# Retrieval with two dense chunks of five token tiles and six gathered tiles, with one-hots made on ScalarE inside the turns

### What does this kernel compute?

```python
q = (x @ Wq).reshape(b, t, H, 2, DK)
sim1 = jnp.einsum('bthd,hkd->bthk', q1, keys[:, :, 0, :])
sim2 = jnp.einsum('bthd,hkd->bthk', q2, keys[:, :, 1, :])
s1, i1 = jax.lax.top_k(sim1, K)
s2, i2 = jax.lax.top_k(sim2, K)
all_scores = (s1[..., :, None] + s2[..., None, :]).reshape(b, t, H, K * K)
all_indices = (i1[..., :, None] * NK + i2[..., None, :]).reshape(b, t, H, K * K)
final_scores, pk_idx = jax.lax.top_k(all_scores, K)
final_indices = jnp.take_along_axis(all_indices, pk_idx, axis=-1)
w_down = e_down[final_indices]
w_up = e_up[final_indices]
hidden = jax.nn.silu(jnp.einsum('btd,bthkd->bthk', x, w_down))
hidden = hidden * jax.nn.relu(final_scores)
out = jnp.einsum('bthk,bthkd->btd', hidden, w_up)
```

### Which lines change?

The dense part takes 10 tiles in two chunks of five; six tiles are gathered, 192 row pairs in place of 160. A chunk has 640 columns, more than one PSUM bank, so each expert block goes in two column units of 380 and 260. A step of `G` has 20 tokens (5 groups) in place of 16, 32 steps in the head and 32 in the turns of the first chunk. A turn is one expert block. The raw tiles `ed` and `eu` and the tile `at` have one buffer each, `gu` four, and `xc` holds half of a chunk. Inside the turns the one-hots are made by ScalarE as relu(1 - |second - column|), where VectorE compared before; the one-hots of the head stay on VectorE. The query projection no longer regroups tokens in the matmul's operand; the copy out of PSUM does it. The diff, cut to its core:

```diff
-NG = 5
-CHUNKS = ((0, 3), (3, 7), (7, 11))
+NG = 6
+CHUNKS = ((0, 5), (5, 10))
...
-                                     rhs=queries[:, c, h * P:(h + 1) * P].rearrange("p (s a g) -> p a s g", s=8, a=4),
+                                     rhs=queries[:, c, h * P:(h + 1) * P],
...
-            act.activation(qT[h][:, :, :], q_ps[h], ACT.Copy).then_inc(qT_ready, 1)
+            act.activation(qT[h][:, :, :].rearrange("p n (a l) -> p n a l", a=4), q_ps[h].rearrange("p n (l a) -> p n a l", a=4), ACT.Copy).then_inc(qT_ready, 1)
...
-    NQ, CH = 3, 512
-    TG, S, SG, LAG, ND = NT - NG, 32, 8, 12, 5
+    NQ, CH, CUT = 2, 5 * P, 380
+    TG, S, SG, LAG, ND, NW = NT - NG, 32, 8, 12, 5, 4
     NU = NG * S
     tiles = [b - a for a, b in CHUNKS]
     begun = [a for a, b in CHUNKS]
     EB = A["L3_ffn_e_down"].shape[0]
-    NP = EB // 2
-    GR = CH // 4 // EB
-    NO = TG * P // (4 * GR)
-    N0 = tiles[0] * P // (4 * GR)
+    GR = 5
+    TS = 4 * GR
+    NS = CH // TS
+    NB = NQ * EB
+    columns = (slice(0, CUT), slice(CUT, CH))
+    unit_tiles = (range(0, 2), range(2, 5))
...
+    G = ph.sb("G", [P, EB, NS, TS])
+    xc, xh, xl = ph.sb("xc", [P, 2, CH]), ph.sb("xh", [P, DC, CH], F32R), ph.sb("xl", [P, DC, CH], F32R)
+    ed, edh, edl = ph.sb("ed", [P, DC, P]), two("edh", [P, DC, P], F32R), two("edl", [P, DC, P], F32R)
+    eu, euh, eul = ph.sb("eu", [P, D]), two("euh", [P, D], F32R), two("eul", [P, D], F32R)
+    atl, ath = two("atl", [P, CH], F32R), two("ath", [P, CH], F32R)
+    at, oh2, oh1 = ph.sb("at", [P, CH]), ph.sb("oh2", [P, GR, P]), ph.sb("oh1", [P, GR, P])
...
+    xs = [ph.sb("xs", [P, D]), spare]
+    gd, gu = ph.sb("gd", [P, ND, D]), ph.sb("gu", [P, NW, D])
+    small = (oh2[:, :, :], at[:, :].rearrange("p (g n) -> p g n", g=GR))
+    large = (oh1[:, :, :], gd[:, :, :].rearrange("p k c -> p (k c)")[:, 0:CH].rearrange("p (g n) -> p g n", g=GR))
...
+    o_ps = ph.ps("o_ps", [P, 5, D])
+    hB = ph.ps("hB", [P, D])
+    hA = ph.ps("hA", [P, 2 * D])
+    h_ps = (hA[:, 0:CUT], hB[:, 0:CH - CUT])
+    g_ps = [hA[:, 2 * D - CH:2 * D].rearrange("p (g n) -> p g n", g=GR),
+            o_ps[:, :, :].rearrange("p a c -> p (a c)")[:, 0:CH].rearrange("p (g n) -> p g n", g=GR)]
...
+    for n in range(NB):
+        c = 3 + (n >= EB and n % 8 in (2, 4, 6))
+        pairs_in.append(range(u, min(u + c, NU + LAG)))
+        u = pairs_in[-1].stop
...
+        def load_down(n):
+            sp.wait_ge(edl_ready, n)
+            sp.dma_start(ed[:, :, :], A["L3_ffn_e_down"][bass.ds(n % EB, 1)].rearrange("e p c k -> p (e c) k")).then_inc(ed_in, 16)
+
+        def load_up(n):
+            sp.wait_ge(eul_ready, n)
+            sp.dma_start(eu[:, :], A["L3_ffn_e_up"][bass.ds(n % EB, 1)].rearrange("e p c -> p (e c)")).then_inc(eu_in, 16)
+
+        def load_x(q, k):
+            if 2 * q + k:
+                sp.wait_ge(xl_ready, DC * q + 2 * k)
+            sp.dma_start(xc[:, :, :], xT_dram[q][:, 2 * k:2 * k + 2, :]).then_inc(xc_in, 16)
+
+        sp.dma_start(eu[:, :], A["L3_ffn_e_up"][0]).then_inc(eu_in, 16)
+        sp.dma_start(ed[:, :, :], A["L3_ffn_e_down"][0]).then_inc(ed_in, 16)
+        load_x(0, 0)
+        load_down(1)
+        load_x(0, 1)
+        load_x(1, 0)
+        with sp.Fori(1, EB) as n:
+            load_up(n)
+            load_down(n + 1)
...
+        def weigh(s, silus):
+            pe.wait_ge(sl_ready[0], silus)
+            pe.wait_ge(oh_near, s - NS + 1)
+            pe.wait_ge(oh1_ready, s + 1)
+            for g in range(GR):
+                last = pe.matmul(g_ps[0][:, g, :], lhsT=oh2[:, g, :], rhs=oh1[:, g, :], start=True, stop=True)
+            last.then_inc(g_ready, 1)
...
+        def hidden(n, h, u, pieces=None):
+            if u == 0:
+                pe.wait_ge(edl_ready, n + 1)
+            for c in range(DC):
+                if pieces is not None:
+                    pe.wait_ge(xl_ready, pieces + c + 1)
+                for m, (w, x) in enumerate(((edh, xh), (edh, xl), (edl, xh))):
+                    last = pe.matmul(h_ps[u], lhsT=w[h][:, c, :], rhs=x[:, c, columns[u]],
+                                     start=(c == 0 and m == 0), stop=(c == DC - 1 and m == 2))
+            last.then_inc(h_ready[u], 1)
+
+        def add_up(n, h, u, closing=False):
+            if u == 0:
+                pe.wait_ge(eul_ready, n + 1)
+            pe.wait_ge(atl_ready[u], n + 1)
+            for a in unit_tiles[u]:
+                for w, x in ((ath, euh), (ath, eul), (atl, euh)):
+                    last = pe.matmul(o_ps[:, a, :], lhsT=w[h][:, a * P:(a + 1) * P], rhs=x[h][:, :], start=False, stop=False)
+                if closing:
+                    pe.matmul(o_ps[:, a, :], lhsT=zero[:, :], rhs=zero[:, 0:1].to_broadcast([P, D]), start=False, stop=True).then_inc(summed, 1)
+            if u:
+                last.then_inc(used, 1)
...
+        def turn(n, h, q, first=False):
+            pe.wait_ge(sl_ready[0], n + 1)
+            if q == 0:
+                pe.wait_ge(G_ready, n + NS)
+            hidden(n + 1, 1 - h, 0)
+            if first:
+                if q:
+                    pe.wait_ge(y_ready, begun[q])
+                begin()
+            add_up(n, h, 0)
+            if q == 0:
+                weigh(n + NS, n + 2)
+            pe.wait_ge(sl_ready[1], n + 1)
+            hidden(n + 1, 1 - h, 1)
+            add_up(n, h, 1)
...
+        def keep(s):
+            act.wait_ge(g_ready, s + 1)
+            Gs = (G[:, :, s, :] if s < NS else G[:, s - NS, :, :]).rearrange("p e (g a) -> p g a e", a=4)
+            act.activation(Gs, g_ps[s % 2 if s < NS else 0].rearrange("p g (a e) -> p g a e", a=4), ACT.Copy).then_inc(G_ready, 1)
+
+        def spread(s):
+            act.wait_ge(cmp_ready, s // 2 + 1)
+            if s >= 2:
+                act.wait_ge(g_ready, s if s > NS else s - 1)
+            gs = slice(s % 2 * GR, s % 2 * GR + GR)
+            for a in range(2 if s < NS else 4):
+                rows_ = slice(a * EB, (a + 1) * EB)
+                last = act.activation(large[s % 2 if s < NS else 0][rows_, :, rows_], cmp1[s // 2 % 2][rows_, gs, :], ACT.Copy)
+            last.then_inc(oh1_ready, 1)
+
+        def distances(s):
+            for g in range(GR):
+                last = act.activation(oh2[:, g, :], io[:, :], ACT.Abs, scale=-1.0, bias=second[:, s * GR + g:s * GR + g + 1])
+            last.then_inc(far, 1)
+
+        def near(s):
+            act.wait_ge(far, s - NS + 1)
+            act.activation(oh2[:, :, :], oh2[:, :, :], ACT.Relu, scale=-1.0, bias=ones[:, 0:1]).then_inc(oh_near, 1)
...
+        def turn(n):
+            silu(n, 0)
+            if n:
+                up_high(n)
+            high(n, 0)
+            if n < NB - 1:
+                down_high(n + 1)
+            hidden_units(n)
+            if 0 < n < EB:
+                keep(NS + n - 1)
+            if n < EB:
+                distances(NS + n)
+            silu(n, 1)
+            if n < EB:
+                spread(NS + n)
+                near(NS + n)
+            high(n, 1)
...
+        def turn(n):
+            js, m = pairs_in[n], (NS + n) // 2 + 1
+            building = n % 2 == 0 and m < NS
+            weight(n, 0)
+            if n:
+                up_low(n)
             gathered(js[:1])
-            low(n + 1, 1, cols)
-            if k == NP - 1 and q < NQ - 1:
-                split_x(q + 1)
-            m = (n + N0) // 2 + 2
-            if more:
-                one_hot(n + N0 + 2, 0)
-            if 2 * m < NO:
-                mark(m, m % 2, head=m < HM + 2)
-            if ahead:
-                down_low(n + 3, 1)
-            if 2 * m < NO:
-                put_weights(m, m % 2)
+            low(n, 0)
+            if n < NB - 1:
+                down_low(n + 1)
+            if building:
+                mark(m)
             gathered(js[1:2])
-            if more:
-                one_hot(n + N0 + 3, 1)
-            if ahead:
-                up_low(n + 2, 0)
+            if building:
+                put_weights(m)
+            weight(n, 1)
             gathered(js[2:])
-
-        dve.wait_ge(io_made, 1)
-        mark(0, 0, again=False)
-        mark(1, 1, again=False)
-        for m in range(2):
-            put_weights(m, m)
-        for h in range(2):
-            one_hot(h, h)
-        mark(2, 0)
-        up_low(0, 0)
-        put_weights(2, 0)
-        down_low(0, 0)
-        for h in range(2):
-            one_hot(2 + h, h)
-        mark(3, 1)
-        down_low(1, 1)
-        put_weights(3, 1)
-        split_x(0)
-        with dve.Fori(2, N0 // 4 + 1) as i:
-            for d in range(2):
-                mark(2 * i + d, d)
-                one_hot(4 * i + 2 * d - 4, 0)
-                put_weights(2 * i + d, d)
-                one_hot(4 * i + 2 * d - 3, 1)
-        for h in range(2):
-            one_hot(N0 + h, h)
-        for q in range(NQ):
-            dve.wait_ge(G_ready, min(N0 + q * EB, NO) + 2)
-            for k in range(NP):
```

(229 more changed lines are left out.)

226 lines of the change are left out of this document (67 added, 159 removed).

### Where does the old version spend its time?

The page is one execution under the profiler, slowest core; times in us unless marked ns, Lnnn a source line. Parts: engine busy times, 40 slices in busy tenths (PEclk is TensorE's granted clock), DMA queues, the critical chain, the costliest instruction groups (busy, mean ns, idle before and its releaser), DMA issues. The chain is left out here.

```text
span 1650.8 us, 23200 instructions
## 1 busy us (share of the span) xinstructions
PE 1351.9 (82%) x6614; PEld 1012.2 (61%) x6614; DVE 1395.2 (85%) x2938; ACT 852.0 (52%) x1719; POOL 549.7 (33%) x653
## 2 busy tenths in 40 slices
PE   4899369886999677466764894699999999998999
PEld 2455234445788543344632784589887888877877
DVE  5999869875887698799479899779999999987877
ACT  4488646652333162776525442666665565543433
POOL 0000035543110000000006243456666666666552
PEclk9999779997999866698785998799999999999999
DMA  6230010000000040355300010278887988888874
GB/s 227 95 131 14 18 66 1 0 0 1 1 1 0 4 153 0 115 191 168 94 1 0 20 52 1 64 212 236 256 259 229 278 253 249 250 239 256 248 239 164
DMA packets 92659, 197.48 MB, mean 120 GB/s; under 512 B 16104, under 2 KB 25960, under 8 KB 91808
## 3 DMA queue, kind: packets, MB, share of 16 engines
q0 software_dynamic: 26912, 89.94, 19.5%
q1 hardware_dynamic: 65664, 106.61, 19.3%
HBM read 181.04 MB, written 15.47 MB: 119 GB/s over the span
## 5 line engine op out<-in xcount | busy, mean ns | idle before, releaser
L2584 POOL DMA_INDIRECT L3f_gd<-rows,idx x160 | 177.3, 1108 | 141.6 <-DVE L3f_gd L2857 105.8
L2584 POOL DMA_INDIRECT L3f_gu<-in_L_ffn_e_up,idx x160 | 165.2, 1032 | 70.2 <-issue 46.3
L2664 PE MATMUL L3f_o_ps<-L3f_euh,L3f_ath 128*128 128x512 f32 x352 | 143.8, 409 | 15.0 <-DVE L3f_atl L2835 12.2
L2655 PE MATMUL L3f_h_ps<-L3f_xh,L3f_edh 128*128 128x512 f32 (+1 forms) x384 | 145.8, 380 | 0.0
L2655 PE MATMUL L3f_h_ps<-L3f_xl,L3f_edh 128*128 128x512 f32 (+1 forms) x384 | 142.8, 372 | 0.0
L2655 PE MATMUL L3f_h_ps<-L3f_xh,L3f_edl 128*128 128x512 f32 (+1 forms) x384 | 142.7, 372 | 0.0
L2664 PE MATMUL L3f_o_ps<-L3f_euh,L3f_atl 128*128 128x512 f32 x352 | 139.2, 395 | 0.0
L2664 PE MATMUL L3f_o_ps<-L3f_eul,L3f_ath 128*128 128x512 f32 x352 | 139.0, 395 | 0.0
L2640 PE MATMUL L3f_g_ps<-L3f_oh 128*128 128x128 f32 x704 | 97.0, 284 | 35.6 <-POOL L3f_oh L2601 28.7
L2871 DVE SCALAR_TENSOR_TENSOR X<-L3f_gu,L3f_coef,X 128x512 f32<-128x512 f32 x160 | 119.2, 745 | 1.0
L2640 PEld LDWEIGHTS L3f_g_ps<-L3f_oh 128*128 128x128 f32 x704 | 93.2, 198 | 43.0 <-issue 37.7
(11 more groups left out here) (591 smaller groups left out, 3696.3 us busy)
## 6 DMA issues: line engine op xcount, KB each, us to landing
L3f_eu<-in_L_ffn_e_up SPq DMA_DIRECT2D x96, 256.0 KB
L3f_ed<-in_L_ffn_e_down SPq DMA_DIRECT2D x96, 256.0 KB
L2x_ed<-in_L_ffn_e_down SPq DMA_DIRECT2D x32, 256.0 KB, 3.3
rows<-L2x_eo SPq DMA_DIRECT2D x32, 256.0 KB, 2.4
wgu<-in_L_ffn_w_gate_upT SPq DMA_DIRECT2D x4, 1408.0 KB, 7.6
X<-in_x SPq DMA_DIRECT2D x4, 1024.0 KB, 10.2
L0x_V<-in_ctxT SPq DMA_DIRECT2D x8, 512.0 KB, 4.3
L1f_C<-in_ctx SPq DMA_DIRECT2D x2, 2048.0 KB, 12.7
```

What stands on the lines that cost most here:

```text
L2584: pool.indirect_dma_start(buf[j % ND][:, :], None, table, bass.IndirectOffsetOnAxis(ap=idx[:, j:j + 1], axis=0)).then_inc(sem[j % ND], 16)
L2655: last = pe.matmul(h_ps[h][:, 0:cols], lhsT=w[h][:, c, :], rhs=x[:, c, 0:cols], start=(c == 0 and m == 0), stop=(c == DC - 1 and m == 2))
L2664: last = pe.matmul(o_ps[a][:, :], lhsT=w[h][:, a * P:(a + 1) * P], rhs=x[h][:, :], start=False, stop=False)
```

### How long did it take before?

| | |
|---|---|
| median of 3 runs | 1649.69 us |
| profiled execution, its own time | 1652.5 us |
| its span in the trace | 1650.8 us |
| mean granted TensorE clock | 0.909 |
| PE busy | 1351.9 us (82%) |
| DVE busy | 1395.2 us (85%) |
| ACT busy | 852.0 us (52%) |
| POOL busy | 549.7 us (33%) |

### What was predicted before the run?

TensorE and VectorE together were taken to bound the retrieval stage. 1038 + 53 head + 502 floor + 38 stalls + 6 seam = 1637 us, less about 4 is 1633, rounded down to 1628; range 1600 to 1662.

### Faster or slower?

New time over old: 1.0588, so slower.

The changed kernel takes 1746.7 us (median of 10 runs, 1741.39 to 1753.82); the kernel before took 1649.5 us beside it (10 runs). The ratio is 1.0588, with a 95% interval of 1.0564 to 1.0613: 97 us slower. The profiled execution spans 1745.9 us, against 1650.8.

The account below looks back on a forecast made before the run.

Parts of the forecast that it names:

- the 546 us predicted for the chunks: Both chunks of the retrieval stage: a floor of 502 us, plus 38 us of stalls and 6 us for the chunk seam.
- Removed work of VectorE: Retrieval stage: one-hots leaving save 34 us, fewer split passes 44 us, 32 more gathered rows add 46; net about 32 less.
- TensorE's time: Turns of the chunks: an expert block costs TensorE 7.0 us, 8.1 with the weighing of the first chunk; 484 us in all.
- the weighing: First chunk: extra TensorE work in each expert block, which raises the block from 7.0 to 8.1 us.
- The head: Start of the retrieval stage: 32 steps instead of 24, each a quarter larger, about 53 us instead of 32.
- Stalls and transfers: Both chunks: stalls of 0.6 us a block, 38 us, and 6 us of seam; transfers grow to about 141 MB.
- a floor of 502 us: Both chunks: 32 blocks at TensorE's 8.1 us plus 32 at VectorE's 7.6 us, against some 577 us before.
- the way to the other side: Loads in the chunks: if transfers cannot exceed 254 GB/s where 270 is needed, single-buffered loads stall every block; about 1665 us.

### Why was the prediction wrong?

Predicted were 1628 us (1600 to 1662), and faster with a chance of 0.68; measured were 1746.7 us, 97 us slower than before.

**The main cause, the step left out: GpSimd's indirect DMAs.** The prediction summed TensorE and VectorE and counted the gathers only as work of VectorE and as bytes. It put nothing for their number: the change raises it from 320 to 384 and shortens the stage that has to hold them. With the 192 gathers of up rows replaced by plain DMAs of the same bytes from SyncE (which leaves out the choice of the up rows), the kernel took 1631.0 us in place of 1746.7; with 192 indirect DMAs of 32-byte rows, which nobody reads, put back beside them, 1765.9 us. So the loss hangs on how many indirect DMAs GpSimd issues and not on their bytes. The old kernel gained only 23 us from the same replacement.

**How it reached the other engines.** The trace shows two ways. The first is GpSimd's rate. Each indirect DMA costs it 1.37 us (1.10 busy, the rest gap). The second chunk has 195 of them, 267 of its 313 us, where it took 248 us with plain loads; VectorE, whose order is fixed, waited 32.7 us there for up rows, and TensorE waits behind it. The first chunk has 188, 257 us, less than the 266 us that it took with plain loads, and VectorE waited 1.6 us for rows; yet it lost 51 us. So the rate is not the whole. The second way is idle time of ScalarE that no named event ends: 34 us in the first chunk and 31 in the second, none with plain loads. With the thin indirect DMAs VectorE waited under 6 us for rows, these stops were 144 us, and the loss was 135 us. The stops thus come with dense issue on GpSimd, and in sum they are larger than the waits for late rows: 65 against 34 us in the changed kernel, 144 against 6 with the thin ones. These are sums of waits and not a division of the 116 us.

A stop also costs clock. After the one of 7.85 us shown below, TensorE had been idle for 5.9 us and was granted the lower of its two levels, 1.2 GHz (0.50), for the next 3 us:

```profile
1599.50:1602.50 3.00, 2.87 (x9) 2.88 (x10) 3.00 (x9) 0.42 (x1) 2.56 (x2) 0.50 0.75 198
```

Its matmuls of 380 columns started 0.32 us apart there, in place of 0.17. In the two chunks the same matmuls kept TensorE busy for 281 and 253 us at a mean granted clock of 0.93 and 0.92, and for 260 and 230 us at 0.99 and 0.97 with plain loads.

Pieces for it stood in the old profile: 177.3 and 165.2 us busy for 160 gathers each, and 82 us of gaps, 1.33 us each. Times 384/320 that is 509 us, 93% of the 546 us predicted for the chunks. The old kernel, with 424 us of it in 577, had GpSimd waiting 130 us for VectorE, and three stops of ScalarE of 3.7 to 6.1 us.

**Removed work of VectorE, right.** About 32 us less were forecast; its busy time in the stage fell from 542 to 508 us. In the second chunk a turn takes 7.75 us with plain loads, with VectorE busy for 230 of 248 us, against 7.6 forecast.

**TensorE's time, near.** 8.1 us a turn in the first chunk were forecast, 8.3 measured with plain loads, and TensorE busy 260 of 266 us there. The forecast had taken 1.1 us for the weighing, what four groups cost in the old trace (1.05 us); a step now has five, 1.3 us by the same row, which gives the 8.3.

**The head, mis-sized.** 32 steps were put at 53 us; they take 76, 2.4 us a step against 1.4 before. No engine is full in it by far: with ScalarE's copy cut from 1.43 to 0.70 us the head still took 72 us, with ScalarE at 45 of 72, VectorE at 41, TensorE at 45. What is left is waiting of the engines for one another, as far as the busy times tell; which hand-over takes it was not tried.

**Stalls and transfers.** 0.6 us a turn were forecast for stalls, 44 us with the seam, on a floor of 502 us, and the way to the other side was seen in bandwidth, at 1665 us. With plain loads the chunks took 514 us, so stalls and seam were 12 us. That this kernel's 1631.0 us lie so near the 1628 forecast is luck: the head took 23 us more and the chunks 32 us less than forecast. Bandwidth was not the limit: 285 GB/s passed in the second chunk with plain loads, 226 with gathers. Single raw buffers cost little: ScalarE waited for the two tables' loads about 10 us in the whole changed kernel.

**What the change is worth without the issue limit.** With the up rows loaded plainly in both, old and new took 1634.9 and 1631.0 us, the same within their intervals. The chunks went from some 557 to 514 us, the head from 33 to 76: what the turns gave, the head took.

**What stays open.** How GpSimd's issue would stop ScalarE, no run shows. The waits of ScalarE in the changed kernel, by what ended them ("remote" is a releaser that the trace cannot name; total, times, longest):

```profile
ACT L3f_at L2750 <- remote: 58.5, 18, 9.3
...
ACT L3f_G L2761 <- remote: 6.7, 2, 5.1
```

These waits of ScalarE are 29 us in the old kernel and 65 in the new one, 130 in the new one with the faster copy into `G` alone, 177 with the one-hots on VectorE as well, 144 with the thin indirect DMAs, and none in the three kernels with the up rows loaded plainly and no thin DMAs. They do not follow the total time (1746.7, 1756.0, 1750.2 and 1765.9 us), so their sum cannot simply be taken off. The longest stand ahead of a silu whose inputs are there: in the following stop the matmuls of its input had ended at 1587.8 us.

```profile
1592.13 0.95 POOL L2602 DMA_INDIRECT L3f_gd<-rows,idx  x1 [0.30 <-issue]
1593.38 0.95 POOL L2602 DMA_INDIRECT L3f_gu<-in_L_ffn_e_up,idx  x1 [0.30 <-issue]
1595.50 0.49 ACT L2750 ACTIVATE L3f_at<-L3f_hA 128x380 f32<-128x380 f32 x1 [7.85 <-remote]
...
1598.11 1.22 POOL L2602 DMA_INDIRECT L3f_gd<-rows,idx  x1 [3.78 <-DVE L3f_gd L2897]
```

All 12 stops over 2.5 us in the changed kernel lie where GpSimd issues with gaps of 0.3 us. Eight of them end 1.0 to 2.2 us after an issue that is followed by a pause of 2.9 to 3.9 us, as here: GpSimd pauses because VectorE, held up by ScalarE, frees no buffer, and shortly after that ScalarE goes on. The other four end within an issue or right behind one. How the 116 us divide between late rows, stops and clock is not settled.

### What carries over to other kernels?

Count instructions on the engine that issues indirect DMAs as you count matmuls: number times duration plus gap, against the length of the stage and of each chunk. An engine at 33% of the span can cost time where its work is packed into one stage. Leave it slack: here the first chunk lost 51 us with GpSimd's issues at 257 of its 317 us. To see what a gather costs apart from its bytes, replace it by a plain load of the same size from a queue with room, and then put a thin gather beside it.

By the Trainium skill, page "DMA: Bandwidth & Descriptors", section "SWDGE vs HWDGE vs iDMA", DMAs of GpSimd have their descriptors computed in software on that engine, and those of SyncE get them from hardware. The runs agree as far as they go: with the 192 up rows loaded by SyncE the kernel was 116 us faster, at the same bytes.

### What did the runs show of the hardware?

- An indirect DMA of 128 rows occupies GpSimd for 1.08 us at 32 bytes a row and 1.09 at 2048, with a gap of about 0.3 us to the next.
- A ScalarE copy of 128x640 elements from PSUM took 1.43 us on average when neighbouring writes lay 80 or 2560 bytes apart, and 0.70 us with runs of 20 neighbours or more; the source's order changed with it, so which side costs is not separated. The Trainium skill, page "SBUF — State Buffer", section "Door 1: The DMA port swizzle", tells of 16-byte lines in SBUF, four fp32 values, with a penalty for each access that crosses to a new one; the times agree with it, and no run here shows more than that.
- TensorE was granted 0.93 and 0.92 of its clock in the chunks of the changed kernel, where it had idle time, and 0.99 and 0.97 in those with plain loads, where it had little.
- ScalarE stops of up to 10.7 us that no named event ends came only in the kernels with 320 or 384 indirect DMAs in this stage (29 to 177 us in all), and in none of the three with 160 or 192.
